# The last retention unit's projection, two LayerNorms and the closing step of x, rearranged in a four-layer transformer kernel

## The diff under test

Retention now stops at the standard deviation of its last unit. The reciprocal, the spread over features, the gate, the projection, the addition to x and the LayerNorms of units 2 and 3 are events (`r_...`) of stage f1, between those of its first pair; the buffers they share are held over both stages. In f1 the means over tokens, their small network and its constants are computed by pair, half the sequences each, and the swapped copy of xt is loaded by pair. In both feed-forward stages the last step changes: ScalarE computes (1 + alpha * rstd) * x - mean * alpha * rstd by its scale and bias, one signal a tile, VectorE adds beta * twist to that and writes x in the same operation, and the separate addition is gone; `poly` has three more operations, and the order of the closing events differs.

```diff
-    ev = [("a", 0), ("a", 1), ("g1", 0, 0), ("g1", 1, 0), ("ctx",), ("l2", 0, 0), ("a", 2), ("glob", 0), ("g2", 0, 0),
-          ("l3", 0, 0), ("glob", 1), ("a", 3), ("glob", 2), ("g3", 0, 0), ("g1", 2, 0), ("z", 0, 0), ("g1", 3, 0)]
-    for n in range(CYCLES - 1):
-        ev += slot(1, n, 0, n) + [("twist",)] * (n == 0) + slot(0, n + 1, 1, n)
+    globs = lambda i, *steps: [("glob", i, n) for n in steps]
+    if late:
+        ev = [("r_rec",), ("r_dev", 2), ("a", 0), ("a", 1), ("g1", 0, 0), ("r_swish",), ("r_norm", 2), ("g1", 1, 0), ("r_spread",),
+              ("r_turn", 2), ("r_gated",), ("l2", 0, 0), ("ctx", 0), ("r_proj",), ("g2", 0, 0), *globs(0, 0), ("l3", 0, 0), ("a", 2),
+              *globs(0, 1), ("g1", 2, 0), ("g3", 0, 0), ("z", 0, 0), *globs(0, 2), ("r_stats",), ("r_dev", 3), ("r_norm", 3),
+              ("tanh", 0, 0), ("tanh", 1, 0), ("r_turn", 3), ("a", 3), ("g1", 3, 0), ("zc", 0, 0), ("c", 0, 0), ("ctx", 1), ("c", 1, 0),
+              ("zcopy", 0, 0), *globs(1, 0), ("l2", 1, 0), *globs(1, 1, 2)]
+        done = {e for e in ev}
+        ev += [e for e in slot(1, 0, 0, 0) if e not in done]
+    else:
+        ev = [("a", 0), ("a", 1), ("g1", 0, 0), ("g1", 1, 0), ("ctx", 0), ("l2", 0, 0), ("a", 2), *globs(0, 0),
+              ("g2", 0, 0), ("l3", 0, 0), *globs(0, 1), ("a", 3), *globs(0, 2), ("g3", 0, 0), ("g1", 2, 0),
+              ("z", 0, 0), ("g1", 3, 0)] + slot(1, 0, 0, 0)
+    ev += [("twist",)] + slot(0, 1, 1, 0)
+    for n in range(1, CYCLES - 1):
+        ev += slot(1, n, 0, n) + slot(0, n + 1, 1, n)
     last = CYCLES - 1
     ev += [("zcopy", 0, last), ("l2", 1, last), ("tcol", 0), ("poly", 0), ("g2", 1, last), ("l3", 1, last), ("alpha", 0),
-           ("beta", 0), ("g3", 1, last), ("zc", 1, last), ("alpha", 1), ("add", 0), ("beta", 1), ("zcopy", 1, last), ("tcol", 1),
-           ("poly", 1), ("alpha", 2), ("alpha", 3), ("add", 1), ("stats", 0), ("stats", 1),
-           ("beta", 2), ("norm", 0), ("add", 2), ("beta", 3), ("norm", 1), ("add", 3), ("xt", 0), ("xt", 1),
-           ("stats", 2), ("stats", 3)]
-    return ev + [(kind, u) for kind in ("norm", "xt") for u in HANDED if not retention_follows]
-
-
...
         ts = [sb(f"ts{i}", [P, CYCLES, 2 * TPU]) for i in range(PAIRS)]
         ct = [sb(f"ct{i}", [P, CYCLES, 2 * TPU]) for i in range(PAIRS)]
-        ab = [sb(f"ab{i}", [P, 6, 2 * TPU]) for i in range(PAIRS)]
...
@@ -823,11 +834,21 @@
         p3 = [ps(f"p3{i}", [P, UT]) for i in range(PAIRS)]
         pz = lambda t: (p2, p3)[t % 2][t // 2]
         pg = p3[1]
+        span = UT * UNITS // PAIRS
+        parts = PAIRS if late is not None else 1
+        per = BATCH // parts
+        if late is not None:
+            ln.bank = lambda u: p2[1]
+            r_rec_ready, r_swish_ready, r_gated_ready, r_x_done = (
+                sem(n) for n in ("r_rec_ready", "r_swish_ready", "r_gated_ready", "r_x_done"))
+            r_spread_mm, r_proj_mm = sem("r_spread_mm"), sem("r_proj_mm")
+            spread_bank = [pa[2], p2[1]]
+            x_last = x_res[:, TILES - TPU:TILES, :].rearrange("p i e -> p (i e)")
         if ln_next is not None:
             ln_next.bank = lambda u: pa[u]
         small_ready = sem("small_ready")
-        xp_loaded = sem("xp_loaded")
...
@@ -853,9 +873,12 @@
         @block.sync
         def _(sp):
-            for half in range(2):
-                sp.dma_start(xp[64 * half:64 * half + 64, :], ln.xt[64 - 64 * half:128 - 64 * half, :]
-                             ).then_inc(xp_loaded, 16)
+            for i in range(PAIRS):
+                sp.wait_ge(ln.xt_ready, 2 * i + 2)
+                cols = slice(span * i, span * (i + 1))
...
                                  ).then_inc(stored, 16)
                 sp.wait_ge(stored, 16 * UNITS)
-            sp.wait_ge(xp_loaded, 32)
+            for i in range(PAIRS):
+                sp.wait_ge(xp_loaded[i], 32)
+
+        if late is not None:
+            @block.gpsimd
+            def _(pool):
+                for hg in range(2):
+                    nc.gpsimd.tensor_tensor(late["gated"][hg][:, :], late["o"][hg][:, :], late["gate"][:, hg, :], ALU.mult
+                                            ).then_inc(r_swish_ready, 1)
...
@@ -876,18 +909,36 @@
             TS(c1m[:, :], wcol("c1"), sign, -1.0, ALU.mult, ALU.mult).then_inc(small_ready, 1)
             for e in events:
                 if e[0] == "ctx":
-                    nc.vector.tensor_reduce(ctx_sum[:, :], ln.xt[:, :].rearrange("p (b t) -> p b t", b=BATCH), AX_X, ALU.add
+                    i = e[1]
+                    dve.wait_ge(ln.xt_ready, UNITS // parts * (i + 1))
+                    nc.vector.tensor_reduce(ctx_sum[:, per * i:per * (i + 1)],
+                                            ln.xt[:, SEQ * per * i:SEQ * per * (i + 1)].rearrange("p (b t) -> p b t", b=per), AX_X, ALU.add
                                             ).then_inc(ctx_ready, 1)
+                elif e[0] == "r_norm":
+                    ln.normalise_on_vector(dve, chain, e[1])
+                elif e[0] == "r_gated":
+                    dve.wait_ge(r_spread_mm, 1)
+                    for hg in range(2):
+                        dve.wait_ge(r_swish_ready, hg + 1)
+                        TT(late["gated"][hg][:, :], spread_bank[hg][:, :], late["gated"][hg][:, :], ALU.mult).then_inc(r_gated_ready, 1)
+                elif e[0] == "r_stats":
+                    dve.wait_ge(r_proj_mm, 1)
+                    TT(x_last, pa[3][:, :], x_last, ALU.add).then_inc(r_x_done, 1)
+                    dve.wait_ge(r_x_done, 1)
+                    ln.statistics(chain, UNITS - 1)
                 elif e[0] == "twist":
+                    dve.wait_ge(ln.xn_ready, TILES)
                     for block_out, (block_in, by) in enumerate([(2, 1.0), (3, -1.0), (0, -1.0), (1, 1.0)]):
                         ins = TS(txn[:, :, 32 * block_out:32 * block_out + 32],
                                  ln.xn[:, :, 32 * block_in:32 * block_in + 32], by, None, ALU.mult)
                     ins.then_inc(txn_ready, 1)
-                elif e == ("c", 0, 0):
+                elif e in [("c", 2 * i, 0) for i in range(parts)]:
+                    i = e[1] // 2
+                    own = slice(per * i, per * (i + 1))
                     dve.wait_ge(small_ready, 1)
-                    dve.wait_ge(glob_act, 3)
-                    TS(k0[:, :], tg[:, :], k7[:, 0:1], 0.1, ALU.mult, ALU.add).then_inc(k0_ready, 1)
-                    dve.wait_ge(k0_ready, 1)
+                    dve.wait_ge(glob_act, 3 * i + 3)
+                    TS(k0[:, own], tg[:, own], k7[:, 0:1], 0.1, ALU.mult, ALU.add).then_inc(k0_ready, 1)
+                    dve.wait_ge(k0_ready, i + 1)
                 if e[0] == "c":
                     _, t, n = e
...
                     dve.wait_ge(ab_ready, u // 2 + 1)
                     dve.wait_ge(txn_ready, 1)
                     for k in range(TPU):
                         n, t = TPU * u + k, TPU * (u % 2) + k
+                        dve.wait_ge(axn_ready, n + 1)
                         ins = nc.vector.scalar_tensor_tensor(
-                            out=x_res[:, n, :], in0=txn[:, n, :], scalar=ab[u // 2][:, 5, t:t + 1], in1=x_res[:, n, :],
+                            out=x_res[:, n, :], in0=txn[:, n, :], scalar=ab[u // 2][:, 5, t:t + 1], in1=axn[:, n, :],
                             op0=ALU.mult, op1=ALU.add)
-                    ins.then_inc(beta_added, 1)
-                elif e[0] == "add":
-                    u = e[1]
-                    dve.wait_ge(beta_added, u + 1)
-                    dve.wait_ge(axn_ready, u + 1)
-                    tiles = slice(TPU * u, TPU * (u + 1))
-                    TT(x_res[:, tiles, :], x_res[:, tiles, :], axn[:, tiles, :], ALU.add).then_inc(x_done, 1)
+                    ins.then_inc(x_done, 1)
                 elif e[0] == "stats" and ln_next is not None:
                     dve.wait_ge(x_done, e[1] + 1)
...
@@ -954,10 +1005,13 @@
         @block.scalar
         def _(act):
             act.wait_ge(mem["rest_loaded"], 32)
-            act.wait_ge(small_ready, 1)
             gelu = lambda dst, src, bias, scale=1.0: nc.scalar.activation(dst, src, ACT.Gelu, bias=bias, scale=scale)
             for e in events:
-                if e[0] == "g1":
+                if e[0] == "r_dev":
+                    ln.deviation(act, e[1])
+                elif e[0] == "r_turn":
+                    ln.copy(act, e[1])
+                elif e[0] == "g1":
...
                     _, t, n = e
+                    act.wait_ge(small_ready, 1)
                     act.wait_ge(z_mm, done[("z", t // 2, n)])
...
@@ -999,11 +1056,11 @@
                     act.wait_ge(ab_ready, u // 2 + 1)
                     for k in range(TPU):
                         n, t = TPU * u + k, TPU * (u % 2) + k
-                        ins = nc.scalar.activation(axn[:, n, :], ln.xn[:, n, :], ACT.Copy,
-                                                   scale=ab[u // 2][:, 4, t:t + 1])
```

(133 more changed lines are left out.)

17 lines of the change are left out of this document (11 added, 6 removed).

## What the kernel has to compute

```python
def _L0_ffn_ref(x, ...):                     # x as (8, 256, 128)
    global_context = x.mean(axis=1, keepdims=True)
    gf = _global_net(global_context, ...)    # gelu, gelu, sigmoid; one number per sequence
    out = x
    for _ in range(NUM_CYCLES):              # 3
        tf = _coupling_net(out, ...)         # 128 -> 128 -> 64 -> 32 -> 1, gelu between, sigmoid at the end
        combined = 0.7 * gf + 0.3 * tf
        coupling = BASE_COUPLING + adaptive_range * (combined - 0.5) * 2.0
        out = out + coupling * _twist(out)   # twist(twist(out)) is -out
    return out

x = x + attention(_layernorm(x))
x = x + _L0_ffn_ref(_layernorm(x))           # stage f0
x = x + retention(_layernorm(x))             # group norm, gate by silu, projection
x = x + _L0_ffn_ref(_layernorm(x))           # stage f1
```

## The kernel as it stood

| what | value |
|---|---|
| time, median of 3 (lowest to highest) | 512.88 us (512.28 to 513.5) |
| the profiled execution's time, and its span | 513.54 us, 511.7 us |
| busy in the span: PE, DVE, ACT, POOL | 414.8, 301.9, 238.8, 61.7 us |
| 352 to 450 us (retention), busy PE, DVE, ACT; granted clock | 89.36, 59.95, 33.59 us; 0.95 |
| 450 to 467 us (end of retention, start of f1) | 10.82, 6.16, 4.41 us; 0.72 |
| 467 to 497 us (the cycles of f1) | 27.36, 16.12, 17.77 us; 1.00 |
| 497 to 512 us (end of f1) | 3.48, 10.24, 7.09 us; 0.73 |

### Its profile

How to read it: one execution, slowest core, us unless ns; L and a number is a source line. 1 busy time by engine, 2 the same in 40 slices (tenths; PEclk the granted TensorE clock), 3 DMA queues, 4 the chain that set the end, 5 groups by cost and what they waited for, 6 DMA issues and landing times. The chain is left out here.

```text
span 511.7 us, 8306 instructions
## 1 busy us (share of the span) xinstructions
PE 414.8 (81%) x3008; PEld 249.7 (49%) x3008; DVE 301.9 (59%) x702; ACT 238.8 (47%) x478; POOL 61.7 (12%) x83
## 2 busy tenths in 40 slices
PE   0738899999999999999994289927999999657991
PEld 0436655666666665767543223414555556442330
DVE  7337555676666767676633227486564676741747
ACT  1210346565656565556583046676613422215554
POOL 9500000321000000000100000000551011100000
PEclk9965589999999999999997589975999999969996
DMA  6279545564885568563022030000000000003002
GB/s 200 90 238 300 184 125 153 149 141 116 234 241 144 140 205 216 145 163 103 26 70 87 20 84 1 2 0 1 0 1 1 1 1 1 1 12 73 0 1 83
DMA packets 37305, 48.00 MB, mean 94 GB/s; under 512 B 5072, under 2 KB 26192, under 8 KB 36688
## 3 DMA queue, kind: packets, MB, share of 16 engines
q1 hardware_dynamic: 37264, 47.47, 33.2%
HBM read 26.75 MB, written 19.14 MB: 90 GB/s over the span
## 5 line engine op out<-in xcount | busy, mean ns | idle before, releaser
L523 DVE TENSOR_REDUCE a_mx<-a_work 128x2 f32<-128x512 f32 (+1 forms) x192 | 124.6, 688 | 54.9 <-PE a_work L717 54.9
L602 ACT ACTIVATE a_probs<-a_st 128x512 f32<-128x512 f32 x192 | 103.5, 597 | 35.5 <-PE a_st L634 23.2
L717 PE MATMUL a_work<-a_kst,a_qbd 128*128 128x256 f32 (+1 forms) x512 | 99.1, 312 | 9.8 <-DMA a_qbd<-scratch_parts 9.8
L717 PEld LDWEIGHTS a_work<-a_kst,a_qbd 128*128 128x128 f32 x512 | 85.1, 211 | 35.2 <-issue 19.4
L634 PE MATMUL a_st<-a_qbd,a_kst 128*128 128x512 f32 x128 | 51.2, 419 | 2.1 <-ACT a_probs L602 2.1
L654 PE MATMUL a_pv<-a_probs,a_vx 128*32 128x256 f32 x512 | 40.9, 391 | 0.4 <-ACT a_probs L602 0.4
L484 POOL TENSOR_TENSOR a_o_nrm<-a_o_val,a_o_rec 128x512 f32<-128x512 f32 x8 | 10.2, 1277 | 170.7 <-DMA a_o_rec<-scratch_r 158.8
L638 PE MATMUL a_st<-a_qbd,a_kst 128*128 128x512 f32 x64 | 29.2, 482 | 1.3 <-ACT a_probs L602 0.9
L1306 DVE TENSOR_TENSOR r_masked<-r_s,const 128x1024 f32<-128x1024 f32 x16 | 19.4, 1215 | 17.8 <-PE r_s L1445 17.8
L634 PEld LDWEIGHTS a_st<-a_qbd,a_kst 128*128 128x128 f32 x128 | 23.0, 188 | 8.4 <-ACT a_probs L602 6.0
L156 PE MATMUL a_work<-const,ln_xn 128*128 128x128 f32 x32 | 7.8, 390 | 23.8 <-DVE ln_xn L142 23.5
(11 more groups left out here) (165 smaller groups left out, 638.4 us busy)
## 6 DMA issues: line engine op xcount, KB each, us to landing
a_kst<-scratch_parts SPq DMA_DIRECT2D x16, 512.0 KB, 4.3
a_qbd<-scratch_parts SPq DMA_DIRECT2D x64, 128.0 KB, 4.6
scratch_parts<-a_khi SPq DMA_DIRECT2D x16, 256.0 KB, 3.1
scratch_parts<-a_qhi SPq DMA_DIRECT2D x16, 256.0 KB, 3.5
scratch_o<-a_o_raw SPq DMA_DIRECT2D x8, 512.0 KB, 2.8
scratch_parts<-a_klo SPq DMA_DIRECT2D x8, 256.0 KB, 3.0
scratch_parts<-a_qlo SPq DMA_DIRECT2D x8, 256.0 KB, 3.8
a_o_rec<-scratch_r SPq DMA_DIRECT2D x8, 256.0 KB, 3.4
```

The source lines that it names most:

```text
L523: nc.vector.tensor_reduce(mx[:, AJ * qt + j:AJ * qt + j + heads, g], bank[:, :].rearrange("p (h k) -> p h k", h=heads), AX_X, ALU.max).the ...
L602: nc.scalar.activation(probs[n % 4][:, 512 * half:512 * (half + 1)], st[m % 3][:, :], ACT.Exp, scale=A_SCALE).then_inc(probs_ready, 1)
L717: ins = pe.matmul(bank[:, width * i:width * (i + 1)], q[:, g, j + i, at:at + P], k[:, g, own], start=True, stop=True)
```

## Forecast, written ahead of the run

Waits between engines, not throughput, were taken to bound the seam and both last steps. The terms -2.3 (seam), +1.6 (f1's end) and +2.2 (f0's end) summed to +1.5 us: 514.3 us, range 511.2 to 516.6.

## Measured

Change in run time: +1.0%.

| what | before | after |
|---|---|---|
| time, median of 4 (lowest to highest) | 512.58 us (511.7 to 513.5) | 518.98 us (516.32 to 519.92) |
| ratio after / before, 95% interval | | 1.0105 (1.0058 to 1.0153) |
| the profiled execution's time, and its span | 513.54 us, 511.7 us | 516.32 us, 514.5 us |
| busy in the span: PE, DVE, ACT | 414.8, 301.9, 238.8 us | 416.1, 302.0, 246.2 us |

The change makes the kernel about 1% slower: some 5.4 us by the ratio, 6.4 us between the medians. The execution that has the trace is the fastest of the four of after, so the trace shows 2.8 us of that. No engine got much more work; ScalarE's 7.4 us more lie in its new scale-and-bias operation and in more table loads.

What follows compares the result with a forecast made beforehand.

Steps and rivals of the forecast that it cites:

- Where the change acts, waits bound the kernel: At the seam from retention to f1 and each feed-forward stage's last step: waits between engines, not throughput, set the time.
- The last step costs 2.2 us in the first stage and 1.6 in the last: Ends of f0 and f1: dearer ScalarE operation, longer small chain, beta ahead; f0 2.2 us later, f1 about 1.6.
- The seam gives 2.3 us: Retention to f1: second pair's first third-layer matmul at about 471.6 us instead of 473.91, a gain of 2.3 us.
- a case for the full clock: In the seam: perhaps 4 us gained if TensorE keeps its full clock over the shorter gap.
- one for half clock until the projection was done: In the seam: no gain if TensorE stays at half clock until the projection is done.
- The table loads: In the seam: ScalarE pays 1.28 us each to go from Gelu to the square root and back to Tanh.
- The case for a gain: Seam gives 5 us, ScalarE's delay at the ends only half as large: about 510.5 us; chance of faster 0.24.

## Afterwards

### Why the prediction was wrong

The kernel got 1.0% slower, with a ratio of 1.0105 (1.0058 to 1.0153) and again 1.0098 (1.0066 to 1.0131); forecast was a small loss of 1.5 us, 514.3 us with an upper bound of 516.6, and the median was 518.98 us. The forecast was a sum of three terms: -2.3 us for the seam from retention to the last stage, +2.2 us for the end of the first feed-forward stage and +1.6 us for the end of the last one.

Some words are used below. The two feed-forward stages are f0 and f1. The seam runs from the variance matmul of retention's last unit to the second pair's first fourth-layer matmul in f1. A close is the end of a feed-forward stage, from its last fourth-layer matmul on. The single-column matmuls are the sixteen small ones (`32x1`) ahead of the last chain of small operations, and beta is VectorE's operation that adds beta * twist to a unit.

**The main cause** has two parts. The new last step lengthens the close of each feed-forward stage, by 1.6 to 2.2 us in the first and 1.4 to 2.1 us in the last (four traces with that step, against the kernel before); the new last step alone, with the seam as before, took 1.0037 of the time before (1.0 to 1.0075). And the rearranged seam, which at the full clock is 4.7 us shorter (30.38 against 35.05 us), gives nothing, because TensorE runs much of it at 1.2 GHz. The numbers that show it: with the rearrangement alone the kernel took 1.0028 of the time before (0.9993 to 1.0062); with seven spare matmuls added, which held the granted clock at 1.00 through the stretch where the change has 0.53, it took 0.9936 (0.9913 to 0.9959). The whole change went from 1.0098 to 0.9991 of the time before with four spare matmuls.

**Where the change acts, waits bound the kernel: right for the closes, half right for the seam.** Up to the transposes of the last unit the seam is bound by waits: TensorE is busy for 1.54 of the 5.25 us from 458 to 463.25 us. Behind them, from 463.25 to 477.5 us, it is busy for 12.30 of 14.25 us at a mean granted clock of 0.54, and there its speed sets the length.

**The last step costs 2.2 us in the first stage and 1.6 in the last: right in mechanism, too high for the first.** The steps were these: ScalarE's operation with scale and bias is dearer (0.40 us a tile instead of 0.31), the small chain is longer (from its first operation to the release of ScalarE 2.06 us instead of 1.58), the second unit's beta stands ahead of the second pair's chain, and in the last stage the dropped additions win a part back. All stand in the trace. What blurs the sizes is TensorE's clock, which falls at a different moment of the close in each execution: the single-column matmuls took 1.05 to 1.80 us. Without their time the close grew by 1.5 to 1.6 us in the first stage, where 2.2 were forecast, and by 1.4 to 1.5 in the last, where 1.6 were. With beta moved behind the chain each close got about 0.5 us shorter on the same count. That the longer wait ahead of these matmuls (2.26 us instead of 1.41) makes the clock fall sooner is possible and not shown: they took 1.05 us in two of ten closes with the longer wait, and 1.31 in one close with the old one. The Trainium skill, "ScalarE: Activation LUTs", section "What ACT_TABLE_LOAD costs", says that each per-partition pointer operand adds about 93 ns to an activation; the trace agrees, as going from one pointer to two took a tile from 0.306 to 0.398 us.

**The seam gives 2.3 us: this is the step that failed.** Over the whole seam the new order lost 0.2 to 0.3 us in the three traces that have the whole change without spare matmuls, and 1.7 us in the kernel with the seam alone. The forecast counted up to the second pair's first third-layer matmul. There the gain was 1.0 to 1.8 us, and 4.7 with seven spare matmuls. Behind that point it counted no loss, and from there to the fourth layer half clock took another 1.5 to 2.7 us. It had a case for the full clock, 4 us, and one for half clock until the projection was done, none; it had none for the half clock that came. The projection ran at the full clock, which was back by 449 us; the clock fell behind it, at 459.2 us in the trace of the change, and stayed at half for 17 us. Transposes, first layer, single-column matmuls, second and third layer of the second pair and half of the accumulations ran in it. What that took is the difference between the seams at half and at full clock: 35.2 to 36.7 us against 30.38 us, so 4.9 to 6.3 us.

The kernel before had its half clock here too, from 456.1 to 463 us, at and behind the end of a wait of 3.89 us for the same LayerNorm, but with little more in it than transposes and the first layer of two units. The change brings the first pair forward, and then TensorE stands 3.33 us behind this LayerNorm with the whole second pair still to do. In the trace of the change the LayerNorm's statistics were done at 456.6 us and its square root ran at 461.5: ahead of it in ScalarE's order stood three Gelus, the Tanh of the small network over the means, which waited 1.63 us for TensorE, and a table load. No run moved it forward. The Trainium skill, "TensorE: Matmul & The Clock Gate", section "HAM oscillation — how this bites in real kernels", describes a wait between bursts of matmuls after which the next burst starts at the low clock; the trace agrees in that 0.50 stands behind the wait of 3.33 us, but the clock had fallen 0.7 us before that wait began.

**The table loads.** Two in mid-chain were counted, to the square root and back. There are three: the table that was loaded for Tanh behind the square root did not serve Gelu, which took one more load of 1.28 us. That third load runs while TensorE makes the first layer of the last unit, so little of it shows: at the full clock ScalarE's Gelu followed its matmul by 0.13 us.

**The range was too narrow.** The seam was priced by one walk, and the bound above held only 2.3 us for it and for the spread of executions together. The same kernel's executions spread by more: the kernel before took 511.4 to 519.1 us over 31 of them. In two traces the clock fell to half for some 3 us in the middle of the untouched first feed-forward stage; in one of them the stretch from its first matmul to its last fourth layer took 32.81 us instead of 31.08. The case for a gain does not add up as told, either: 5 us for the seam and half of the 3.8 us for the ends make about 509.8 us, where it said 510.5.

**What stays open.** The two parts alone cost 1.4 and 1.9 us, and both together 5.0; the intervals (-0.4 to 3.2, 0 to 3.9, 3.4 to 6.7 us) allow the parts to add up, and also that they disturb each other. The two traces of the whole change are 2.8 and 4.4 us longer than the one before: the two closes add 3.6 and 3.8 us, and retention, where the full clock came back earlier, takes 0.8 and 0.3 off. Both are of the fastest execution of their set, and what the slower ones did is not shown.

### What to carry to other kernels

Work brought forward ahead of a dependence that still must be waited for can leave the long wait in mid-chain instead of near its end; price the matmuls behind it at half clock until a trace shows otherwise, and try spare matmuls in the wait and in the gaps around it before giving up the order. Here that turned a ratio of 1.0028 into 0.9936. When a walk through the new order gives a gain, walk on to the point where both versions do the same again: here 1.5 to 2.7 us were lost behind the point at which the forecast stopped. An operation that saves another engine's work can still lose where the engine that now does it sets the end: count the engine that the last signal comes from, tile by tile. And before two closes are compared, take off what the clock's moment of falling adds: up to 0.75 us here, more than the 0.5 us that one change of order was worth.

### What the runs showed of the hardware that was not expected

The half clock lasted long in a stretch that was far from idle. In the trace of the change TensorE was granted 0.50 from 459.2 to 476.2 us, though from 463.25 us on it was busy for most of the time (12.34 of the 18 us from 458 to 476), with waits of 0.68, 0.34 and 0.93 us. The fall itself came while the engine was computing, behind waits of 1.40 and 1.49 us and ahead of the one of 3.33. With seven spare matmuls in the waits ahead of the transposes and behind them the clock held through the whole stretch; with four, one of them in the wait of 1.49 us and three in that of 3.33, it fell at 467.6 us.

A table load of ScalarE took 1.28 us and nothing beside it: the load at 461.85 stands 0.02 us behind the operation before it, and the first Tanh 0.01 us behind the load. The Trainium skill, "ScalarE: Activation LUTs", section "What ACT_TABLE_LOAD costs", puts about 1.38 us of draining on top of 1.28 us; here the load agrees and the draining does not show, so the measurement decides.

Falls of the clock of some 3 us also came in the cycles of a feed-forward stage, one in f0 and one in f1, each for about 1.7 us of time, in both traces of the new seam with the old last step and in none of the other six.
